# A kernel of four graph layers: its loop over pairs of samples is written out, with every wait on a constant

## Chip, core and metric

The kernel runs on one core of a Trainium2 chip. The metric is the device time of one execution in microseconds (us), as a median of several runs. One more execution was recorded by the hardware profiler; all rows below are of that one. A core has engines that run side by side, each with an instruction queue of its own: TensorE (PE; its weight loads are shown as PEld), VectorE (DVE), ScalarE (ACT), GpSimd (POOL) and SyncE (SP). They meet only through semaphores.

## What is computed

`x` has 32 samples of 256 rows and 512 columns. Each of four layers normalises the rows of `x`, takes the positive part, computes a graph layer of it and adds that to `x`. `adj` is one 256 by 256 matrix for all samples, and no sample needs another.

```python
h = jnp.maximum(_layernorm(x), 0.0)
x = x + _L0_gnn_ref(h, wq, wk, adj, bm)        # attention over the 512 columns, then adj
h = jnp.maximum(_layernorm(x), 0.0)
x = x + _L1_gnn_ref(h, adj, W_lang, W_grav, W_V, W_O, ...)   # two kernels of rows, mixed
h = jnp.maximum(_layernorm(x), 0.0)
x = x + _L2_gnn_ref(h, adj, adj, bias)         # (adj * adj) applied to h
h = jnp.maximum(_layernorm(x), 0.0)
x = x + _L3_gnn_ref(h, adj, W_lang, W_grav, W_V, W_O, ...)   # as layer 1, other weights
```

## The kernel before

The samples go in 16 pairs. One sample of a pair uses the buffers with names in `_a` and the PSUM banks `bank_a`, the other those in `_b`. Each engine has a list of steps in a table `ORDER`, written by hand, with the parts `head`, `loop` and `tail`. A step such as `B0OT` is: sample b of the newer pair, layer 0, step `OT`; a small letter means the pair before. So two pairs are in flight at any time, and one trip of the loop holds the first part of one pair's work and the rest of the pair before.

The function `run` writes such a list for one engine. The head is written with pair 1 as the newer one, the loop is a hardware loop of that engine over pairs 2 to 15, and the tail ends the last pair. Every engine has its own loop of 14 trips: it jumps back 13 times, and no barrier stands at a jump. A wait is for a semaphore to reach `sample * per + n`. In head and tail this is a constant; in the loop `sample` is a register, and a register instruction works the number out ahead of the wait.

At the seam between two trips these steps matter. The list of PE ends with `B0AT3` (attention, lines 533, 534, 537), `B0OT` (turns the attention's result of sample b, line 549, once it has been scaled) and `A2S` (lines 679 and 478), and then begins again with `A0QA` (line 478, inputs `wqk_h`, `wqk_l`). The scaling that `B0OT` waits for stands at the start of DVE's next trip: DVE's list begins

```python
A0BS0 A0BS1 a1Y0 a1Y1 A0ST a2BS0 a2BS1 a2ST A0N a2N b0RS b0OM0 b0OM1 ...
```

`A0BS` is line 918 on `xin_a`, `a1Y` line 1095 on `xs_a`, `ST` lines 924 to 928, `A0N` and `a2N` line 942, `b0RS` line 988 and `b0OM` line 993 (`tmp_b`) and, on ACT, line 800. The last step of DVE's list is `b3Y1`, line 1095 on `xs_b`.

Of the kernel before, what the change touches and what calls it, by code (L numbers as in the profile page):

```python
# [163 lines left out]
def build(nc, x, adj, wq, wk, bm, w_lang1, w_grav1, w_v1, w_o1, gate1, sigma1, bias2,  # L164
# [3 lines left out]
    PAIRS = B // 2  # L168
# [3 lines left out]
    with ExitStack() as ctx:  # L172
# [249 lines left out]
        def run(eng, name, steps):  # L422


            def write(part, i):
                for step in ORDER[name][part].split():
                    number = int(step[-1]) if step[-1].isdigit() else 0
                    do = steps[step[2:].rstrip("0123456789")]
                    do(int(step[0] in "Bb"), i - int(step[0].islower()), int(step[1]), number)

            write("head", 1)
            with eng.Fori(2, PAIRS) as i:
                write("loop", i)
            write("tail", PAIRS)

# [2 lines left out]
        @block.sync  # L438
        def _(sp):
            def load(s, j, layer, n):  # L440

                if later(j):
                    sp.wait_ge(x1_done[s], x1_done.at(j, 0))
                sp.dma_start(xin[s][:], x_dram[2 * j + s]).then_inc(xin_landed[s], 16)

            def load_small(s, j, layer, n):
                with nc.allow_non_contiguous_dma(reason="a few small vectors"):
                    sp.dma_start(adj_sb[:], adj.rearrange("(t p) m -> p t m", p=P)).then_inc(c_landed, 16)
                    sp.dma_start(wqk_f[:, :, 0], wq.rearrange("(t p) -> p t", p=P)).then_inc(c_landed, 16)
                    sp.dma_start(wqk_f[:, :, 1], wk.rearrange("(t p) -> p t", p=P)).then_inc(c_landed, 16)  # L450
                    sp.dma_start(bm_col[:], bm.rearrange("(t p) -> p t", p=P)).then_inc(c_landed, 16)
                    sp.dma_start(bias_row[:], bias2.partition_broadcast(P)).then_inc(c_landed, 16)
                    for k, a in enumerate((gate1, gate3, sigma1, sigma3)):
                        sp.dma_start(gl[:, k:k + 1], a.to_broadcast((P, 1))).then_inc(c_landed, 16)

            def load_matrix(s, j, job, n):
                if job >= 4:

                    sp.wait_ge(w_lo, splits(min(job - 3, 4)) if job < 6 else splits(4))
                w = JOBS[job][0].rearrange("(t p) n -> p t n", p=P)  # L460
                for half in range(2):
                    sp.dma_start(staging[job % 4][half], w[:, 2 * half:2 * half + 2, :]).then_inc(w_landed[job % 4], 16)

            run(sp, "load", {"X": load, "C": load_small, "M": load_matrix})

        @block.tensor
        def _(pe):
# [267 lines left out]
            def matrix_product(s, j, job, dt):  # L735
# [4 lines left out]
                for kt in range(DT):  # L740
# [3 lines left out]
                mm.then_inc(tile_ps, 1)  # L744

            run(pe, "pe", {"AD": adj_turn, "MR": max_rows, "TU": matrix_turn, "PR": matrix_product, "SQ": matrix_square,
                           "QA": q_k_columns, "AH": adj_h, "QK": q_k_rows, "AT": attend, "OT": turn_out, "T": turn,
                           "L": project("lang"), "G": project("grav"), "GL": gram("lang"), "GG": gram("grav"),
# [4 lines left out]
        def _(act):  # L753
# [138 lines left out]
            def matrix_hi(s, j, job, n):  # L892
# [3 lines left out]
                for dt in range(DT):  # L896
                    d0, src = (dt * P, square_f) if how == "square" else (0, product_f)
                    act.activation(weight[name[:-1], int(name[-1])][0][:, dt, d0:N], src[dt // 2][:, dt % 2, d0:N],
                                   ACT.Copy, scale=s_of(name)).then_inc(w_hi, 1)

            run(act, "act", {"EX": gate_exp, "AD": adj_split_hi, "CO": matrix_copy, "HI": matrix_hi,
                             "H": h_hi, "AH": adj_h_hi, "QK": q_k, "UV": u_v, "EV": exp_v, "EH": e_hi, "OM": out_even,
                             "AT": attended, "T": turned_hi, "L": project_hi("lang"), "G": project_hi("grav"),
# [379 lines left out]
```

## Time and profile before

| | |
|---|---|
| median of 3 runs | 2093.49 us (2093.05 to 2095.7) |
| the profiled execution, its own time | 2090.38 us |
| its span, first to last instruction | 2088.6 us |
| busy PE, DVE, ACT, POOL | 1954.6, 1591.7, 953.5, 150.3 us |
| mean granted clock of TensorE | 0.982 of full speed |

Busy time of PE is modelled at the end of each matmul, so a busy share near one doesn't mean that it works at its peak. An engine's idle time is named with what ended it; "issue" stands where the profile shows nothing that it waited for.

### The profile page before, as it was taken

How to read it: one execution, taken by the hardware profiler on the slowest of the kernel's cores; microseconds unless marked ns; L12 is line 12 of the kernel's file. 1: busy time of each engine (PE TensorE's matmuls, PEld its weight loads, DVE VectorE, ACT ScalarE, POOL GpSimd, SP SyncE). 2: the span in 40 equal slices, each digit the busy share in tenths (PEclk: the TensorE clock that was granted, in tenths of full speed). 3: DMA queues.
4: the chain of work that ended last, by engine and by line, in shares of the span. 5: the costliest groups of instructions: out<-in, count | busy, mean ns of one | idle time of the engine just before them, and what ended most of it. 6: DMA issues, size and time to landing. Idle time of an engine off the chain costs nothing.

```text
span 2088.6 us, 38883 instructions
## 1 busy us (share of the span) xinstructions
PE 1954.6 (94%) x14796; PEld 1436.8 (69%) x14796; DVE 1591.7 (76%) x4411; ACT 953.5 (46%) x1866; POOL 150.3 (7%) x206
## 2 busy tenths in 40 slices
PE   6879999999999999999999999999999899999997
PEld 3457777677776767777676777767677776767764
DVE  3367888787878878787887878788787877878765
ACT  2354544445444444544444454444445444444532
POOL 0000000000000000000000000000000000000000
PEclk8899999999999999999999999999999999999999
DMA  4100000000000000000000000000000000000000
GB/s 151 41 11 11 21 21 21 21 12 11 22 21 22 21 21 12 11 22 21 22 21 20 14 11 22 21 22 21 22 12 11 22 21 22 21 21 13 1 11 20
DMA packets 23786, 45.41 MB, mean 22 GB/s; under 512 B 2704, under 2 KB 2960, under 8 KB 23568
## 3 DMA queue, kind: packets, MB, share of 16 engines
q1 hardware_dynamic: 14864, 25.70, 3.6%
q10 hardware_dynamic: 8704, 16.78, 2.1%
q8 instruction: 140, 2.29, 0.4%
q14 instruction: 78, 0.64, 0.1%
HBM read 25.70 MB, written 16.78 MB: 20 GB/s over the span
## 4 chain that ended last, share of the span: by engine, by line
issue 44%; PE 31%; DVE 16%; POOL 4%; ACT 4%; DMA 0%; SPq 0%; POOLq 0%; DVEq 0%
PE bank_a L478 14%; PE bank_b L478 7%; PE bank_b L722 2%; PE bank_b L741 2%; PE bank_a L645 1%; DVE stats_b L918 1%; POOL rstd_a L1226 1%; DVE t_ln_a L942 1%; POOL rstd_b L1226 1%; DVE stats_a L918 1%; DVE xs_a L1001 1%; PE bank_b L549 1%; DVE hT_a L1005 1%; DVE t_ln_b L942 1%; DVE PTl_b L959 1%
## 5 line engine op out<-in xcount | busy, mean ns | idle before, releaser
L645 PE MATMUL bank_b<-w_vo_h,hT_b 128*128 128x512 f16 x512 | 168.0, 379 | 0.0
L645 PE MATMUL bank_a<-w_vo_h,hT_a 128*128 128x512 f16 x512 | 168.0, 379 | 0.0
L478 PE MATMUL bank_a<-hT_a,w_grav_h 128*128 128x256 f16 x640 | 113.4, 273 | 6.9 <-ACT hT_a L810 6.6
L478 PE MATMUL bank_b<-hT_b,w_grav_h 128*128 128x256 f16 x640 | 112.4, 275 | 3.7 <-DVE hT_b L1005 1.9
L478 PE MATMUL bank_b<-hT_b,w_lang_h 128*128 128x256 f16 x640 | 112.6, 273 | 0.0
L478 PE MATMUL bank_a<-hT_a,w_lang_h 128*128 128x256 f16 x640 | 112.3, 273 | 0.0
L645 PE MATMUL bank_a<-w_vo_l,hT_a 128*128 128x512 f16 x256 | 97.1, 379 | 0.0
L645 PE MATMUL bank_b<-w_vo_l,hT_b 128*128 128x512 f16 x256 | 97.1, 379 | 0.0
L478 PE MATMUL bank_a<-hT_a,zl_a 128*128 128x256 f16 x768 | 89.1, 273 | 0.0
L478 PE MATMUL bank_a<-hT_a,zg_a 128*128 128x256 f16 x768 | 89.1, 273 | 0.0
L478 PE MATMUL bank_b<-hT_b,zg_b 128*128 128x256 f16 x768 | 89.1, 273 | 0.0
L478 PE MATMUL bank_b<-hT_b,zl_b 128*128 128x256 f16 x768 | 89.1, 273 | 0.0
L757 ACT ACTIVATE h_a<-tmp_a 128x512 f16<-128x512 f32 x32 | 20.0, 628 | 146.8 <-DVE tmp_a L942 146.8
L645 PEld LDWEIGHTS bank_b<-w_vo_h,hT_b 128*128 128x128 f16 x512 | 50.1, 98 | 51.1
L645 PEld LDWEIGHTS bank_a<-w_vo_h,hT_a 128*128 128x128 f16 x512 | 50.1, 98 | 51.0
L478 PE MATMUL bank_b<-vh_b,zl_b 128*128 128x512 f16 x256 | 81.4, 379 | 2.4 <-DVE zg_b L1083 2.4
L478 PE MATMUL bank_a<-vh_a,zl_a 128*128 128x512 f16 x256 | 81.4, 379 | 0.1
L478 PEld LDWEIGHTS bank_b<-hT_b,zg_b 128*128 128x128 f16 x768 | 75.1, 98 | 9.0
L478 PEld LDWEIGHTS bank_a<-hT_a,zg_a 128*128 128x128 f16 x768 | 75.1, 98 | 8.8
L478 PEld LDWEIGHTS bank_b<-hT_b,zl_b 128*128 128x128 f16 x768 | 75.1, 98 | 8.5
L478 PEld LDWEIGHTS bank_a<-hT_a,zl_a 128*128 128x128 f16 x768 | 75.1, 98 | 8.6
L478 PEld LDWEIGHTS bank_a<-hT_a,w_grav_h 128*128 128x128 f16 x640 | 61.3, 98 | 21.0 <-ACT hT_a L810 9.9
(313 smaller groups left out, 5368.5 us busy)
## 6 DMA issues: line engine op xcount, KB each, us to landing
xin_a<-in_x SPq DMA_DIRECT2D x16, 512.0 KB, 3.2
xin_b<-in_x SPq DMA_DIRECT2D x16, 512.0 KB, 3.2
out<-xs_a ACTq DMA_DIRECT2D x16, 512.0 KB, 2.8
out<-xs_b ACTq DMA_DIRECT2D x16, 512.0 KB, 2.8
E_b<-in_L_gnn_W_lang SPq DMA_DIRECT2D x4, 512.0 KB, 5.8
t_ln_b<-in_L_gnn_W_grav SPq DMA_DIRECT2D x2, 512.0 KB, 6.2
KK_b<-in_L_gnn_W_grav SPq DMA_DIRECT2D x2, 512.0 KB, 6.8
r_b<-in_L_gnn_W_O SPq DMA_DIRECT2D x2, 512.0 KB, 6.6
```

Of the source, the lines that this page charges most:

```text
L478: mm = pe.matmul(to, left(a, t), right(b, t), start=start and n == 0, stop=stop and n == len(sums) - 1, skip_group_check=shared)
L549: mm = pe.transpose(bank[s][ot][:, mt * P:(mt + 1) * P], om[s][:, mt, ot * P:(ot + 1) * P], ident[:])
L645: mm = pe.matmul(bank[s][1 + half][:], hT[s][a][:, dt, half * P:(half + 1) * P], w[b][:, dt, :], start=dt == 0 and a == b, stop=dt == DT - ...
L722: mm = pe.matmul(tile_bank(job * DT + dt)[:, 0:(DT - dt) * P], w[:, dt * P:(dt + 1) * P], w[:, dt * P:N], start=kt == 0, stop=kt == DT - 1)
L741: mm = pe.matmul(tile_bank(job * DT + dt)[:], staging[job % 4][kt // 2][:, kt % 2, dt * P:(dt + 1) * P], wo_t[kt], start=kt == 0, stop=kt ...
L757: act.activation(h0[s][0][:, ct, :], t_ln0[s][:, ct, :], ACT.Relu).then_inc(h0h_done[s], 1)
L918: a = dve.bn_stats(stats[s][:, f, ct, :], (xin if f else xs)[s][:, ct, :])
L942: dve.tensor_scalar((t_ln0 if f else t_ln)[s][:, ct, :], (xin if f else xs)[s][:, ct, :], mv[s][:, f, ct, 0:1], rstd[s][:, f, ct:ct + 1], ...
L959: dve.scalar_tensor_tensor(PT[s][1][:, 2 * b:2 * b + 2, :], rows, PT_SCALE / H_SCALE, PT[s][0][:, 2 * b:2 * b + 2, 0:C], ALU.mult, ALU.sub ...
L1001: dve.tensor_tensor(xs[s][:, ot, :], orl[s][:, ot, :], xin[s][:, ot, :], ALU.add).then_inc(x1_done[s], 1)
L1005: dve.scalar_tensor_tensor(hT[s][1][:, 2 * b:2 * b + 2, :], bank[s][b][:], 0.0, hT[s][0][:, 2 * b:2 * b + 2, :], ALU.max, ALU.subtract).th ...
L1226: pool.tensor_tensor(rstd[s][:, 0, :], var_in[s][:, 0, :], minus_half[:], ALU.pow).then_inc(rstd_done[s], 1)
```

## The change

The hardware loop becomes a loop of the program that writes the kernel: the 14 trips stand one behind the other in each engine's list, in the same order of steps, with the pair's number as a constant.

```diff
             write("head", 1)
-            with eng.Fori(2, PAIRS) as i:
+            for i in range(2, PAIRS):
                 write("loop", i)
             write("tail", PAIRS)
```

In the list of DVE before, this is the end of a trip and, behind the dots, the start of the next one (REGISTER_ALU and ISA are the register instructions; `xs_b`, `xs_a` are the samples, `stats_a` the row statistics).

```order
L1083 SCALAR_TENSOR_TENSOR zg_a<-bank_a,vh_a 128x512
L1095 SCALAR_TENSOR_TENSOR xs_b<-bank_b,v_unscale,xs_b 128x512 x2
L432 REGISTER_ALU
L432 COMPARE_AND_BRANCH
...
L432 ISA
L918 BN_STATS stats_a<-xin_a 128x6 x2
L152 ISA
L1094 ISA
L1095 SCALAR_TENSOR_TENSOR xs_a<-bank_a,v_unscale,xs_a 128x512
L1094 REGISTER_ALU
L1095 SCALAR_TENSOR_TENSOR xs_a<-bank_a,v_unscale,xs_a 128x512
L924 COPY carry_a<-stats_a 128x1
```

The same place of DVE's list after the change:

```order
L1083 SCALAR_TENSOR_TENSOR zg_a<-bank_a,vh_a 128x512
L1095 SCALAR_TENSOR_TENSOR xs_b<-bank_b,v_unscale,xs_b 128x512 x2
L918 BN_STATS stats_a<-xin_a 128x6 x2
L1095 SCALAR_TENSOR_TENSOR xs_a<-bank_a,v_unscale,xs_a 128x512 x2
L924 COPY carry_a<-stats_a 128x1
```

The jump and the register instructions are gone, and the engine's own instructions follow each other as before. In one trip of DVE's list 68 rows are register instructions.

In the list of PE before, this is the end of a trip (step `A2S`) and, behind the dots, the start of the next (`A0QA`).

```order
L478 MATMUL bank_a<-h_a,adj_l 128x512
L478 MATMUL bank_a<-h_a,adj_h 128x512 x4
L432 REGISTER_ALU
L432 COMPARE_AND_BRANCH
...
L432 ISA
L489 ISA
L478 MATMUL bank_a<-wqk_h,h_a 128x2
L478 MATMUL bank_a<-wqk_l,h_a 128x2
```

The same place of PE's list after the change:

```order
L478 MATMUL bank_a<-h_a,adj_l 128x512
L478 MATMUL bank_a<-h_a,adj_h 128x512 x4
L478 MATMUL bank_a<-wqk_h,h_a 128x2
L478 MATMUL bank_a<-wqk_l,h_a 128x2
L478 MATMUL bank_a<-wqk_h,h_a 128x2
```

Here too the matmuls now follow each other directly. The lists of ACT, POOL and SP lose their jumps and register instructions in the same way.

## Rows read from the trace of the kernel before

**Rows 1.** The page's first lines: span, and each engine's busy time.

```profile
span 2088.6 us, 38883 instructions
PE 1954.6 (94%) x14796; PEld 1436.8 (69%) x14796; DVE 1591.7 (76%) x4411; ACT 953.5 (46%) x1866; POOL 150.3 (7%) x206
```

**Rows 2.** Waits of the span: who for whom, us in all, times, longest.

```profile
ACT h_a L757 <- DVE tmp_a L942: 146.8, 14, 10.8
...
PE bank_b L549 <- DVE tmp_b L993: 43.3, 15, 3.3
...
DVE stats_a L918 <- issue: 27.7, 13, 2.3
...
PE bank_a L478 <- issue: 4.7, 4, 1.2
```

**Rows 3.** Line 432, by sequencer: duration in ns (min/median/max), first and last start.

```profile
L432 DVEq ALU_OP  x14: 40/40/40, 400.6 to 1984.8; - x14
L432 DVEq COMPARE_BRANCH  x14: 59/72/72, 400.7 to 1984.9; - x14
...
L432 ACTq COMPARE_BRANCH  x14: 40/45/59, 402.3 to 1986.4; - x14
...
L432 PEldq COMPARE_BRANCH  x14: 83/3350/3799, 413.3 to 1995.0; - x14
```

**Rows 4.** Timeline of DVE at a jump: start, us, instruction, idle before it.

```profile
525.50 1.29 DVE L918 BATCH_NORM_STATS2 stats_a<-xin_a 128x6 f32<-128x512 f32 x2 [2.17 <-issue]
...
532.79 0.86 DVE L993 TENSOR_SCALAR tmp_b<-bank_b,rs_b 128x256 f32<-128x256 f32 x2
```

**Rows 5.** Timeline of DVE where the head runs into the loop.

```profile
283.45 1.27 DVE L918 BATCH_NORM_STATS2 stats_a<-xin_a 128x6 f32<-128x512 f32 x2
...
290.73 0.86 DVE L993 TENSOR_SCALAR tmp_b<-bank_b,rs_b 128x256 f32<-128x256 f32 x2
```

**Rows 6.** Timeline of PE: the head's end, then a jump, then a later jump.

```profile
291.35 1.07 PE L549 MATMUL bank_b<-ident,tmp_b 128*128 128x128 f32 x8 [0.97 <-DVE tmp_b L993]
...
533.40 1.94 PE L549 MATMUL bank_b<-ident,tmp_b 128*128 128x128 f32 x8 [3.23 <-DVE tmp_b L993]
...
782.52 0.17 PE L478 MATMUL bank_a<-wqk_h,h_a 128*128 128x2 f16 x1 [1.21 <-issue]
```

**Rows 7.** The 13 jumps: from PE's last L537 group to its first L478 with wqk_h.

```profile
core 0: us, PE busy (x) PEld busy (x) DVE busy (x) ACT busy (x) POOL busy (x), PEclk, DMA share, GB/s
...
529.57:538.79 9.22, 5.99 (x28) 3.52 (x26) 8.64 (x23) 4.49 (x8) 0.94 (x1) 0.81 0.06 9
...
773.55:782.52 8.97, 4.69 (x29) 2.50 (x26) 8.74 (x26) 4.38 (x8) 0.94 (x1) 1.00 0.09 29
...
sum 120.16, PE 74.09 PEld 39.79 DVE 115.54 ACT 57.54 POOL 12.42; mean PE 5.70 PEld 3.06 DVE 8.89 ACT 4.43 POOL 0.96
```

**Rows 8.** The same stretch where no jump stands: into the loop, and in the head.

```profile
289.78:295.27 5.49, 4.52 (x28) 2.59 (x26) 5.49 (x15) 3.75 (x7) 0.00 (x0) 1.00 0.00 0
170.58:176.64 6.06, 4.70 (x29) 2.50 (x27) 5.99 (x19) 4.36 (x8) 0.69 (x1) 1.00 0.00 0
```

**Rows 9.** What lies between: the loop's first 13 trips without the stretches above.

```profile
295.27:407.85 112.58, 111.03 (x886) 83.92 (x885) 89.17 (x248) 53.05 (x104) 8.32 (x11) 1.00 0.06 20
...
sum 1464.12, PE 1443.25 PEld 1091.46 DVE 1146.45 ACT 689.61 POOL 108.08; mean PE 111.02 PEld 83.96 DVE 88.19 ACT 53.05 POOL 8.31
```

**Rows 10.** Timeline of DVE in the head, on constants.

```profile
227.98 1.28 DVE L918 BATCH_NORM_STATS2 stats_b<-xs_b 128x6 f32<-128x512 f32 x2
...
229.63 0.17 DVE L928 TENSOR_SCALAR var_in_b<-mv_b 128x2 f32<-128x2 f32 x1
```

**Rows 11.** Timeline of DVE in the loop, the same four instructions on registers.

```profile
589.94 1.27 DVE L918 BATCH_NORM_STATS2 stats_b<-xs_b 128x6 f32<-128x512 f32 x2
...
591.59 0.17 DVE L928 TENSOR_SCALAR var_in_b<-mv_b 128x2 f32<-128x2 f32 x1
```

**Rows 12.** The page's DMA queues that bring instructions: packets, MB, share.

```profile
q8 instruction: 140, 2.29, 0.4%
q14 instruction: 78, 0.64, 0.1%
```

## The prediction

> **What bounds the kernel now.** I read the page first: PE is busy for 1954.6 of 2088.6 us, DVE for 1591.7 [rows 1]. So the question is where PE stands still. The list of waits answers it: PE's largest wait for an engine, apart from the preparation, is that of line 549 for DVE's `tmp_b`, 43.3 us in 15 times, and the only wait of DVE that the profile can explain by nothing is that of line 918 on `stats_a`, 27.7 us in 13 times [rows 2]. Thirteen is the number of jumps. I then looked at the branch instructions themselves, at the timelines of DVE and PE around one jump, and at the one place where the same steps meet without a jump: where the head runs into the loop's first trip. The first trip is entered by falling through, with the same steps ahead and behind, and it already waits on registers. It is a picture of the seam that the change makes 13 times more.
>
> **The seam, step by step.** At a jump DVE idles 2.17 us ahead of line 918 [rows 4]; over all jumps 27.7 / 13 = 2.13 us [rows 2]. From there to `tmp_b` DVE needs 532.79 - 525.50 = 7.29 us with a jump and 290.73 - 283.45 = 7.28 us without [rows 4, 5]: this chain of DVE is back to back either way, so the hole ahead of it arrives whole at its end. PE waits there for `tmp_b`: 3.23 us at the jump, 0.97 us without, a difference of 2.26 us [rows 6]. That is the first part of the gain.
>
> The second part is on PE behind that wait. [...] In the jump at 773.55 the clock stays at 1.00, and instead PE waits 1.21 us for nothing that is shown ahead of the first matmul of `A0QA` [rows 6, 7]. That is PE's own jump: its branch takes 3350 ns at the median [rows 3]. PE's sequencer reaches the branch while the matmuls of `B0OT` and `A2S` are still queued; they cover most of it at full clock and all of it at half clock. So one jump costs PE either the clock or the rest of its branch.
>
> I need not price these apart, since both are in one stretch: from PE's last group of line 537 to its first matmul with `wqk_h`. The 13 stretches with a jump sum to 120.16 us, 9.24 us each [rows 7]; the one at the loop's entrance takes 5.49 us [rows 8]. The term is 120.16 - 13 x 5.49 = 48.8 us, or 3.75 us a jump, of which 2.2 are DVE's hole and 1.5 are clock or branch on PE.
>
> **Bounds of that term.** The seam inside the head, whose orders differ a little, takes 6.06 us [rows 8]. With it the term would be 120.16 - 13 x 6.06 = 41.4 us. I take 5.49, since there the orders on both sides are the loop's own.
>
> **The other jumps.** ACT's branch takes 45 ns [rows 3], and ACT then waits up to 10.8 us for DVE's `tmp_a` [rows 2], which covers whatever its jump costs and comes about 2.2 us earlier now. POOL and SP have no wait ended by "issue" in that list, and none of its lines names their jumps as what ended a wait. I cost these three at nothing; without that cover ACT's jump could cost at most what DVE's does, and DVE's chain, not ACT, would then still be the later one.
>
> **The register instructions.** DVE executes one in 40 ns [rows 3], and one trip has 68 of them, 68 x 0.04 = 2.7 us. All of that would count only if DVE's sequencer never ran ahead. It does: from line 918 to line 928, the same four instructions take 229.63 - 227.98 = 1.65 us on constants and 591.59 - 589.94 = 1.65 us on registers [rows 10, 11]. From above, the gain is bounded by what PE idles in the bodies of the trips at all, 1464.12 - 1443.25 = 20.9 us [rows 9]; from below by nothing, or by a loss of a few ns where a plain wait replaces a register instruction that carried one. I take nothing, by rows 10 and 11, which are the nearest, and let the range hold 4 us of gain.
>
> **The longer program.** What is added is program text alone. The instruction queues brought 140 packets of 2.29 / 140 = 0.016 MB and 78 of 0.64 / 78 = 0.008 MB [rows 12], for a loop as for straight text, since each trip was fetched anew. I cost the fetch at nothing: inside the bodies, which are straight text already, DVE shows no unexplained wait, all 13 of its kind being at the jumps [rows 2].
>
> **Which rule for a jump.** The branch instruction of DVE lasts 72 ns, that of ACT 45 ns, but PE's lasts 3350 ns and DVE stands idle 2.17 us behind its short one [rows 3, 4]. By the rows a jump is its instruction and a hole behind it or in it. [...]
>
> **Sum.** The profiled execution's own time is 2090.38 us, 1.8 us over its span, and 3.1 us under the median of the runs. 2090.38 - 48.8 = 2041.6 us for such an execution, and 2093.49 - 48.8 = **2044.7 us** for the median of runs, 2.3% less.
>
> **Rivals.**
> The gain comes in part: another wait takes its place. [...] If only DVE's part or only PE's came, the time would be 2093.5 - 13 x 2.2 = 2065 or 2093.5 - 13 x 1.5 = 2074 us.
>
> The change doesn't do what it says: the holes are not the jumps' but belong to the fetch of text at these places, or a jump costs no more than its instructions. DVE would gain 13 x (0.072 + 0.040) = 1.5 us, and the time would be 2092.0 us, the same. For it: the short branch of DVE. Against it: the entrance to the loop has the same text and no hole [rows 5].
>
> Slower: straight text starves PE. [...] The larger packets come 140 / 2088.6 x 112.6 = 7.5 to a trip's body, some 98 in 13 trips. Each would have to cost PE (48.8 + 4.2) / 98 = 0.54 us before the kernel became slower by over 0.2%, to 2098 us. Against it: PE idles 20.9 / 13 = 1.6 us in a body for all reasons together, 0.21 us for each such packet [rows 9].
>
> **How the numbers follow.** 0.2%, about 4 us, is what a measurement of this kernel can tell from no change. I give the full gain 0.86, with a range of its own from 2038 to 2053: the high end is the head's seam (2093.5 - 41.4 = 2052.1), the low end 2041.6 with 4 us for the registers taken off. A part of the gain gets 0.08 (2055 to 2085), no change 0.04, slower 0.02. Faster is 0.86 + 0.08 = 0.94. The first range already leaves out less than 2 in 10, so it is the one that I give.
>
> **What would show it.** In the changed profile the wait of line 918 for "issue" is gone; line 549 waits about 1.0 us for `tmp_b` at every seam, some 15 us in all; the stretch from line 537 to `wqk_h` takes 5.3 to 5.7 us with a clock of 1.00; and the bodies keep their 112.5 us. Wrong would be a body that grows, a wait for "issue" that turns up at changing places of DVE or PE, or a clock that still falls behind line 549.

## The result, and the profile after

The written-out loop takes 2038.05 us (median of 4 runs, 2036.65 to 2038.82) where the kernel before takes 2093.34 us beside it: a ratio of 0.9733, 95% interval [0.9716, 0.975]. The gain is 55.3 us; I had forecast 48.8 us and 2044.7 us. Two more measurements gave 2036.03 us (ratio 0.9721 [0.9704, 0.9738]) and 2038.34 us (0.9717 [0.97, 0.9734]). So the time lies at the low end of my range of 2038 to 2053 us, on it or up to 2 us beyond. Taken as ratios, all three lie below that end, which is 2038 / 2093.49 = 0.9735. The mechanism held; the size of its terms did not.

The page of the profiled execution (own time 2036.65 us, granted clock 0.991): span, busy times, instruction queues. They answer to [rows 1] and [rows 12].

```profile
span 2034.9 us, 36910 instructions
PE 1936.1 (95%) x14764; PEld 1430.7 (70%) x14796; DVE 1588.7 (78%) x4411; ACT 953.6 (47%) x1866; POOL 149.6 (7%) x206
...
q8 instruction: 117, 1.92, 0.4%
q14 instruction: 54, 0.44, 0.1%
```

PE's work is the same (the weight loads are x14796 in both; some matmul records are missing here), but its busy time is 18.5 us shorter. At the lower clock, 0.50 of full speed from 533.40 to 535.34 us of the kernel before, the eight matmuls of line 549 took 1.94 us where they take 1.06 us now, and fewer run at that clock. Both queues brought fewer packets, 23 and 24, although the program is longer.

The list of waits, for [rows 2]. DVE's wait for "issue" of 27.7 us is gone, and no other one of DVE stands in its place. PE's wait for `tmp_b` is down from 43.3 to 12.9 us.

```profile
ACT h_a L757 <- DVE tmp_a L942: 115.7, 14, 8.3
...
PE bank_b L549 <- DVE tmp_b L993: 12.9, 16, 0.9
```

The timelines of DVE and of PE at the seam that answers to the jump at 529.57 [rows 4, 6]:

```profile
515.03 1.41 DVE L1095 SCALAR_TENSOR_TENSOR xs_b<-bank_b,v_unscale,xs_b 128x512 f32<-128x512 f32 x2 [0.84 <-PE bank_b L478]
516.36 1.27 DVE L918 BATCH_NORM_STATS2 stats_a<-xin_a 128x6 f32<-128x512 f32 x2
517.69 1.41 DVE L1095 SCALAR_TENSOR_TENSOR xs_a<-bank_a,v_unscale,xs_a 128x512 f32<-128x512 f32 x2
...
523.47 0.86 DVE L993 TENSOR_SCALAR tmp_b<-bank_b,rs_b 128x256 f32<-128x256 f32 x2
```

```profile
524.09 1.06 PE L549 MATMUL bank_b<-ident,tmp_b 128*128 128x128 f32 x8 [0.81 <-DVE tmp_b L993]
...
528.01 0.17 PE L478 MATMUL bank_a<-wqk_h,h_a 128*128 128x2 f16 x1
```

`xs_b` and `stats_a` now follow each other without a hole. From line 918 to `tmp_b` DVE takes 523.47 - 516.36 = 7.11 us, where it took 7.28 or 7.29 with a register ahead of each wait [rows 4, 5]. PE waits 0.81 us, its eight matmuls of line 549 take 1.06 us, and nothing stands idle ahead of `wqk_h`.

The 13 seams in windows, cut as in [rows 7], with the same columns: the first, and the sum.

```profile
404.97:410.29 5.32, 4.46 (x27) 2.59 (x26) 5.32 (x15) 3.75 (x7) 0.00 (x0) 1.00 0.01 2
...
sum 69.30, PE 58.15 PEld 33.64 DVE 69.30 ACT 48.75 POOL 0.00; mean PE 4.47 PEld 2.59 DVE 5.33 ACT 3.75 POOL 0.00
```

And the 13 bodies between them, as in [rows 9]:

```profile
1705.97:1818.43 112.46, 110.94 (x884) 84.01 (x884) 91.44 (x255) 53.72 (x105) 9.22 (x12) 1.00 0.06 20
sum 1461.88, PE 1441.67 PEld 1092.31 DVE 1188.08 ACT 698.46 POOL 119.79; mean PE 110.90 PEld 84.02 DVE 91.39 ACT 53.73 POOL 9.21
```

The account between the two profiled executions: own time 2090.38 - 2036.65 = 53.7 us. The seams gave 120.16 - 69.30 = 50.9, the bodies 1464.12 - 1461.88 = 2.2, together 53.1. The clock is 1.00 in all 13 seams, where nine had 0.81 or 0.82 [rows 7]. DVE is busy through the whole seam, 69.30 of 69.30 us, and the wait of about 0.8 us for its `tmp_b` is nearly all of PE's idle time there, (69.30 - 58.15) / 13 = 0.86 us.

### The profile page after: what moved, and what is told of

Read it like the earlier page. It is cut to its first block, busy times and chain, and to the rows that moved or that the text cites. A ratio compares the mean times of both kernels' runs of the same rounds, so it can differ in the third digit from the quotient of the medians.

```text
span 2034.9 us, 36910 instructions
## 1 busy us (share of the span) xinstructions
PE 1936.1 (95%) x14764; PEld 1430.7 (70%) x14796; DVE 1588.7 (78%) x4411; ACT 953.6 (47%) x1866; POOL 149.6 (7%) x206
## 4 chain that ended last, share of the span: by engine, by line
PE 65%; DVE 26%; issue 3%; ACT 3%; POOL 2%; DMA 0%; ACTq 0%; SPq 0%; DVEq 0%; POOLq 0%
PE bank_b L478 20%; PE bank_a L478 19%; PE bank_b L645 7%; PE bank_a L645 7%; DVE stats_a L918 3%; DVE xs_a L1095 2%; DVE xs_b L1095 2%; DVE stats_b L918 2%; PE bank_b L722 2%; PE bank_b L741 2%; DVE t_ln_b L942 2%; DVE t_ln_a L942 1%; PE bank_a L620 1%; PE bank_b L620 1%; POOL rstd_a L1226 1%
## 5 line engine op out<-in xcount | busy, mean ns | idle before, releaser
L478 PE MATMUL bank_a<-hT_a,w_grav_h 128*128 128x256 f16 x640 | 113.4, 273 | 6.6 <-ACT hT_a L810 6.6
L478 PE MATMUL bank_b<-hT_b,w_grav_h 128*128 128x256 f16 x640 | 112.7, 275 | 1.9 <-ACT hT_b L810 1.5
L478 PE MATMUL bank_b<-hT_b,w_lang_h 128*128 128x256 f16 x640 | 112.6, 273 | 0.0
L478 PE MATMUL bank_a<-hT_a,w_lang_h 128*128 128x256 f16 x640 | 112.3, 273 | 0.0
L478 PE MATMUL bank_a<-hT_a,zg_a 128*128 128x256 f16 x768 | 89.1, 273 | 0.0
L478 PE MATMUL bank_b<-hT_b,zg_b 128*128 128x256 f16 x768 | 89.1, 273 | 0.0
L478 PE MATMUL bank_a<-hT_a,zl_a 128*128 128x256 f16 x768 | 89.1, 273 | 0.0
L478 PE MATMUL bank_b<-hT_b,zl_b 128*128 128x256 f16 x768 | 89.1, 273 | 0.0
L478 PE MATMUL bank_b<-vh_b,zl_b 128*128 128x512 f16 x256 | 81.4, 379 | 2.4 <-DVE zg_b L1083 2.4
L478 PE MATMUL bank_a<-vh_a,zl_a 128*128 128x512 f16 x256 | 81.4, 379 | 0.1
L478 PEld LDWEIGHTS bank_b<-hT_b,zg_b 128*128 128x128 f16 x768 | 75.1, 98 | 8.9
L478 PEld LDWEIGHTS bank_a<-hT_a,zg_a 128*128 128x128 f16 x768 | 75.2, 98 | 8.7
L478 PEld LDWEIGHTS bank_a<-hT_a,zl_a 128*128 128x128 f16 x768 | 75.2, 98 | 8.5
L478 PEld LDWEIGHTS bank_b<-hT_b,zl_b 128*128 128x128 f16 x768 | 75.1, 98 | 8.6
L478 PEld LDWEIGHTS bank_a<-hT_a,w_grav_h 128*128 128x128 f16 x640 | 61.3, 98 | 20.3 <-ACT hT_a L810 9.9
L478 PE MATMUL bank_b<-hT_b,w_grav_l 128*128 128x256 f16 x320 | 74.6, 275 | 0.0
```

The costliest lines, as they stand in the source:

```text
L478: mm = pe.matmul(to, left(a, t), right(b, t), start=start and n == 0, stop=stop and n == len(sums) - 1, skip_group_check=shared)
```

## The experiments

The theory: what is gained is the holes that the jumps of DVE and PE leave at the seam, with the clock that falls behind them. The rivals: the register instructions are the gain; the jumps of the other engines are; or the holes belong to the fetch of text at these places, with or without a jump. A seam and a body are cut in every kernel as in [rows 7, 9]; three of the expectations (65.0, 67.4 and near 116 us of seams) count them with other bounds, so their sums are not those printed here. Added lines of code shift the line numbers by 1 to 6: line 918 is L921 or L922 below, line 549 is L553, line 432 is L433. Each ratio is to the kernel before as measured beside it; its median was 2093.34 to 2099.09 us on these occasions, so ratios compare better than times.

**No jump, registers kept.** The loop is written out, but the pair's number is put into a register, so that every wait still computes its value.

```diff
-            with eng.Fori(2, PAIRS) as i:
-                write("loop", i)
+            from concourse.bass import OrderedEngineSet
+            pair = nc.alloc_registers(f"pair_{name}", engines=OrderedEngineSet([eng.engine]))
+            for i in range(2, PAIRS):
+                nc.regs_mov(pair, i)
+                write("loop", nc.snap(pair, min_val=2, max_val=PAIRS - 1))
```

> The 14 trips are written out and nothing jumps, but each trip first moves the pair's number into a register and its waits are computed from that, as in the loop: the same register instructions, no jump. If the jumps are the whole gain and the registers cost only a little at the seam (the loop's entrance with registers took 5.49 us, the seams of the changed kernel on constants take 5.33), the seams take 5.5 us, PE waits 1.0 to 1.1 us at line 549, the clock stays at 1.00, and the time is 2040 to 2042 us. If the registers cost nothing at all: 2038. If the registers, not the jumps, had been the cost: near 2093.

> The written-out kernel with registers once more. The first time it was 9.1 us slower than the changed kernel, 4.8 us of them in the seams and bodies, the rest ahead of the loop (first matmul of A0QA at 88.5 instead of 86.0 us) and in the tail (101.2 instead of 99.1 us), where the text is the same in both. If the registers themselves reach those ends, it is 2045 us again, with 88 to 89 us ahead of the loop. If the ends vary from one execution to the next with the place where the clock falls, the seams again sum to 67.4 us and the bodies to about 1581, but the ends are elsewhere, and the time lies between 2039 and 2046 us.

Measured: 2045.09 us (2043.4 to 2045.8), ratio 0.9763 [0.9745, 0.978], which is 3 us above the 2040 to 2042 us that I had expected; and, again on another occasion and another chip, 2041.24 us (2039.42 to 2041.53), 0.9733 [0.9719, 0.9748]. The sums of the 13 seams and of the 13 bodies in the second one's profile:

```profile
sum 71.71, PE 58.17 PEld 33.64 DVE 71.60 ACT 48.94 POOL 0.07; mean PE 4.47 PEld 2.59 DVE 5.51 ACT 3.76 POOL 0.01
...
sum 1463.80, PE 1442.79 PEld 1091.56 DVE 1184.34 ACT 698.39 POOL 120.66; mean PE 110.98 PEld 83.97 DVE 91.10 ACT 53.72 POOL 9.28
```

The jumps alone are worth 120.16 - 71.71 = 48.5 us at the seams, almost what my term said (48.8). The seams are 2.4 us longer than those of the change, the bodies 1.9 us. Twelve of the seams take 5.48 or 5.49 us, 0.16 more than in the change; one takes 5.84, and the same one takes 5.83 in the first profile, so 0.35 of the 2.4 us belongs to that place alone. For the 0.16 us the timeline of DVE shows the reason:

```profile
515.82 1.28 DVE L921 BATCH_NORM_STATS2 stats_a<-xin_a 128x6 f32<-128x512 f32 x2
517.24 1.41 DVE L1098 SCALAR_TENSOR_TENSOR xs_a<-bank_a,v_unscale,xs_a 128x512 f32<-128x512 f32 x2
...
523.09 0.86 DVE L996 TENSOR_SCALAR tmp_b<-bank_b,rs_b 128x256 f32<-128x256 f32 x2
```

From the statistics of `xin_a` to `a1Y` are 1.42 us, 1.33 in the change; to `tmp_b` 7.27, against 7.11. The registers cost 0.16 us of this chain, 0.09 of it at `a1Y`, whose wait they compute; over 13 seams that is 2.1 us.

**Only PE and DVE written out**, and each of the two alone. The other engines keep their loops and jumps.

```diff
-            with eng.Fori(2, PAIRS) as i:
-                write("loop", i)
+            if name in ("pe", "dve"):      # or ("dve",), or ("pe",)
+                for i in range(2, PAIRS):
+                    write("loop", i)
+            else:
+                with eng.Fori(2, PAIRS) as i:
+                    write("loop", i)
```

> Written out on PE and DVE alone; ACT, POOL and SP keep their loops with jumps and registers. If only the jumps of PE and DVE lie on the path, the time is that of the changed kernel, 2037 to 2040 us. If the jumps of ACT, POOL or SP carry a part of the gain, it is above 2042 us, and a wait for ACT or POOL stands at the seam.

> Written out on DVE alone; PE and the others jump. DVE's hole of 2.2 us goes, PE waits about 1.1 us at line 549 and the clock stays at 1.00, but then PE's own branch of 3.3 us is covered by full-clock matmuls only and about 1.3 us of it show ahead of the first matmul with wqk_h, at every one of the 13 jumps. Seam 1.1 + 5.3 + 0.3 = 6.7 us, time about 2058 to 2062 us. If PE's branch hid behind the queue by itself: 2040. If the two parts simply added (2.2 of 3.75 us): 2064.

> Written out on PE alone; DVE and the others jump. DVE's hole stays, so PE waits about 3.4 us for DVE at line 549 at every jump; PE's own branch is gone. If the clock then falls behind that wait as often as in the kernel before (9 of 13), a seam takes 3.5 + 5.1 = 8.5 us and the time is about 2088 us; if it falls at every seam, 2093 to 2096, no gain at all; if PE's branch were the whole second part whatever the clock does, 3.5 + 3.9 = 7.4 us a seam and 2073.

Both: 2035.91 us (2035.28 to 2040.44), ratio 0.9725 [0.9706, 0.9745], the same as the change beside it (2036.03), with the same seams:

```profile
sum 69.25, PE 58.83 PEld 33.60 DVE 69.25 ACT 48.76 POOL 0.00; mean PE 4.53 PEld 2.58 DVE 5.33 ACT 3.75 POOL 0.00
```

The jumps of ACT, POOL and SP cost nothing that shows. In the trace of the kernel before they also have no hole to hide: the next register instruction starts 0.22, 0.12 and 0.12 us (medians) behind the end of their branch, and 2.85 us behind DVE's (part of that beside DVE's last row).

DVE alone: 2061.04 us (2057.12 to 2063.92), 0.9839 [0.9816, 0.9863]. Its waits, and its seams (the last, and the sum):

```profile
PE bank_a L482 <- issue: 17.5, 13, 1.6
...
PE bank_b L553 <- DVE tmp_b L997: 12.9, 16, 0.9
```

```profile
1840.70:1847.54 6.84, 4.70 (x29) 2.50 (x26) 6.77 (x20) 3.75 (x7) 0.00 (x0) 1.00 0.11 38
sum 88.89, PE 61.00 PEld 32.45 DVE 88.17 ACT 48.70 POOL 0.02; mean PE 4.69 PEld 2.50 DVE 6.78 ACT 3.75 POOL 0.00
```

DVE's hole is gone, the wait for `tmp_b` is short, the clock is 1.00 at every seam, and in its place PE stands 17.5 / 13 = 1.35 us behind its own branch: 88.89 - 69.30 = 19.6 us, 1.51 a jump. Behind one of these 13 waits, of 1.38 us, the clock fell in the body that follows (0.50 of full speed from 892.5 to 894.5); the other 12 bodies take 112.48 to 112.94 us:

```profile
890.50:1004.64 114.14, 112.62 (x884) 85.08 (x885) 89.85 (x250) 53.68 (x105) 9.20 (x12) 0.99 0.05 17
```

PE alone: 2081.4 us (2077.63 to 2092.26), 0.9931 [0.9907, 0.9955]. Its waits, then two of its seams and the sum:

```profile
PE bank_b L553 <- DVE tmp_b L997: 43.5, 16, 3.4
DVE stats_a L922 <- issue: 27.2, 13, 2.3
```

```profile
525.72:535.00 9.28, 6.17 (x28) 3.02 (x27) 9.00 (x27) 4.38 (x8) 0.95 (x1) 0.82 0.07 15
647.47:655.06 7.59, 4.47 (x27) 2.59 (x26) 7.40 (x22) 4.37 (x8) 0.94 (x1) 1.00 0.00 0
...
sum 110.92, PE 68.75 PEld 37.28 DVE 107.12 ACT 56.99 POOL 12.96; mean PE 5.29 PEld 2.87 DVE 8.24 ACT 4.38 POOL 1.00
```

DVE's hole stays. Seven seams keep the clock and take 7.59 to 7.70 us, 2.3 more than in the change: the hole alone. At the other six the clock falls and they take 9.27 to 10.55 us. The five of them with a clock of 0.82 take 9.27 to 9.58 us, the six jumps of before with that clock 9.32 to 9.56, though PE has no branch here. So in those jumps the branch lay beside slower matmuls; PE's four waits for "issue" of before [rows 2] are as many as its four jumps at full clock.

So the parts don't add. At the seams DVE alone gives 120.16 - 88.89 = 31.3 us and PE alone 9.2, in sum 40.5; both give 50.9. This is from one profile of each, and the sums depend on how often the clock fell, 9 times before and 6 with PE alone; a second profile of the kernel before, below, has 5.2 us more in its seams. While DVE's hole stays, taking PE's branch away gains only where the clock doesn't fall.

**The loop with a hint.** The jump and the registers stay; one more instruction stands at the start of each trip, which the trace names BRANCH_PREFETCH_HINT (31 ns on PE's sequencer and 39 ns on DVE's, medians of 14). The trace shows nothing of how it works; what goes with it are the rows below.

```diff
-            with eng.Fori(2, PAIRS) as i:
+            with nc.Fori(2, PAIRS, engines=OrderedEngineSet([eng.engine]), hint_back_edge=True) as i:
```

> [...] If what a jump costs is the fetch of the text behind it, the holes of DVE and PE go and the time is that of the written-out kernel with registers, 2045 us, the branch on PE taking about 0.1 us instead of 3.3. If the hole is the jump's own, whatever was fetched, it stays at 2090 to 2095.

Measured: 2043.74 us (2039.45 to 2045.41), 0.9734 [0.9715, 0.9754]; as a ratio that can't be told from the change. The loop's line by sequencer (columns as in [rows 3]), its instruction queues and the sums of its seams and bodies:

```profile
L433 DVEq COMPARE_BRANCH  x14: 55/61/94, 397.7 to 1931.0; - x14
...
L433 PEldq COMPARE_BRANCH  x14: 80/216/252, 408.0 to 1941.1; - x14
```

```profile
q8 instruction: 23, 0.38, 0.1%
q14 instruction: 13, 0.11, 0.0%
```

```profile
sum 71.34, PE 58.16 PEld 33.60 DVE 71.34 ACT 48.69 POOL 0.00; mean PE 4.47 PEld 2.58 DVE 5.49 ACT 3.75 POOL 0.00
...
sum 1462.17, PE 1441.65 PEld 1091.34 DVE 1184.35 ACT 697.82 POOL 120.45; mean PE 110.90 PEld 83.95 DVE 91.10 ACT 53.68 POOL 9.27
```

PE's branch takes 216 ns instead of 3350, no hole stands behind DVE's, and the seams are those of the kernel with registers and no jump. Here a jump as such is nearly free: the seams take 71.34 us with it and 71.71 us without. What costs goes with the packets: the queues brought 23 and 13 where they had brought 140 and 78 [rows 12], that is 9 and 5 fewer for each of 13 jumps.

One hole is left, behind the loop. In the tail DVE stands 2.32 us for "issue":

```profile
1979.24 0.23 DVE L1037 TENSOR_SCALAR nrm_b<-dgl_b,norm_floor 128x2 f32<-128x2 f32 x1 [2.32 <-issue]
```

PE waits 2.5 us in this tail for POOL's `rsl_b`, which waits for that row, and 0.2 us in the change; the stretch behind the last seam takes 103.56 us against 99.45 in the change's profile from the same chip. That is 4.1 of the 7.0 us between the two spans. What DVE waited for there the profile doesn't show.

**Half of the jumps.** Two pairs in one trip: 6 jumps instead of 13.

```diff
-            with eng.Fori(2, PAIRS) as i:
-                write("loop", i)
+            with eng.Fori(0, (PAIRS - 2) // 2) as t:
+                write("loop", t * 2 + 2)
+                write("loop", t * 2 + 3)
```

> Two pairs in one trip: 7 trips, 6 jumps instead of 13, waits on registers. If each jump costs the same 3.7 us, the time is the written-out kernel with registers, 2045, plus 6 x 3.7 = 2067 us. If the number of jumps didn't matter but the loop as such (registers, the loads' addresses): 2093.

Measured: 2069.25 us (2064.78 to 2072.15), 0.9855 [0.9834, 0.9877]. Two of its seams, without and with a jump, and the sum:

```profile
404.49:409.91 5.42, 4.46 (x27) 2.58 (x26) 5.42 (x15) 3.75 (x7) 0.00 (x0) 1.00 0.01 3
522.38:532.04 9.66, 6.14 (x28) 3.47 (x26) 9.01 (x27) 4.49 (x8) 0.95 (x1) 0.82 0.06 20
...
sum 98.39, PE 68.66 PEld 38.25 DVE 94.43 ACT 52.96 POOL 8.07; mean PE 5.28 PEld 2.94 DVE 7.26 ACT 4.07 POOL 0.62
```

The seven seams without a jump take 5.42 to 5.44 us in the very same program in which the six with one take 9.66 to 10.63. The holes stand at the jumps, not at these steps.

**DVE's jump elsewhere.** DVE's loop alone is turned, so that it begins at another step; what it leaves out is written ahead of it and behind it, and it jumps 12 times. `do_all` is `write` for a list of steps. In one kernel it begins at the first `a3T0`, a step ahead of which DVE waits for ACT anyway; in the other at `b0RS`, in the middle of the busy chain that leads to `tmp_b`.

```diff
+            head, loop, tail = (ORDER[name][part].split() for part in ("head", "loop", "tail"))
+            cut = loop.index("a3T0") if name == "dve" else 0      # or "b0RS"
+            do_all(head, 1)
+            do_all(loop[:cut], 2)
+            with eng.Fori(2, PAIRS - int(cut > 0)) as i:
+                do_all(loop[cut:], i)
+                do_all(loop[:cut], i + int(cut > 0))
+            if cut:
+                do_all(loop[cut:], PAIRS - 1)
+            do_all(tail, PAIRS)
```

> DVE's loop alone is turned round: its trip now begins at the first half of step T of layer 3, sample a, where DVE stood idle for 2.3 us waiting for ACT anyway; every step keeps its place in DVE's order, and DVE makes 12 jumps there instead of 13 at the seam. All else loops as before. If the place of a jump decides what it costs, DVE's hole now lies inside that idle time, PE waits about 1.2 us at line 549, and what is left is PE's own branch at full clock: as with DVE written out (2061) plus 2 to 3 us for DVE's registers, 2062 to 2066. If a jump of DVE costs 2.2 us wherever it stands: 2090 or more.

> DVE's loop alone begins at b0RS, ten steps later, so that its 12 jumps stand in the middle of the chain that leads to tmp_b, where DVE has no idle time; all other loops are as before. In the run with DVE's loop begun at a3T0 the row after the jump came 0.24 us behind the branch instead of 2.9, and queue 14 brought 16 instruction packets instead of 78. Theory one, a jump of DVE is harmless only where DVE stands idle anyway: here the hole of 2.1 us is back, 78 packets or so, PE waits 3.2 us for tmp_b at 12 seams, and the time is that of before, 2092 to 2097 us. Theory two, the loop's place in the program's text decides whether a trip's text is brought anew, and idle time has no part in it: no hole, some 16 packets, a seam of 6.7 to 7.0 us as with DVE alone written out, and 2060 to 2068 us. Theory three, a hole at a busy place, but the fetch is partly under way: something between, 2070 to 2085 us.

At `a3T0`: 2064.54 us (2061.8 to 2069.33), 0.9845 [0.9825, 0.9864]. At `b0RS`: 2096.32 us (2092.41 to 2100.32), 1.0 [0.9986, 1.0013]. First the row behind the jump at `a3T0`, and that kernel's queue 14 and seams; then the same of the one at `b0RS`.

```profile
546.26 0.69 DVE L1011 SCALAR_TENSOR_TENSOR hT_a<-bank_a,hT_a 128x512 f16<-128x512 f32 x1 [2.29 <-ACT hT_a L816]
```

```profile
q14 instruction: 16, 0.13, 0.0%
```

```profile
sum 90.64, PE 60.30 PEld 32.38 DVE 89.95 ACT 48.70 POOL 0.04; mean PE 4.64 PEld 2.49 DVE 6.92 ACT 3.75 POOL 0.00
```

```profile
529.54 0.48 DVE L994 RECIPROCAL rs_b<-bank_b 128x1 f32<-128x1 f32 x4 [1.98 <-issue]
```

```profile
q14 instruction: 75, 0.61, 0.1%
```

```profile
sum 122.04, PE 74.81 PEld 40.38 DVE 92.81 ACT 50.62 POOL 1.37; mean PE 5.75 PEld 3.11 DVE 7.14 ACT 3.89 POOL 0.11
```

In the busy chain the hole is back, nothing is gained, and the packets are back as well. At the idle wait the kernel runs as with DVE alone written out, but not for the reason that I had: no hole is hidden there, there is none. From the end of DVE's branch to its next register instruction the trace has 0.24 us (median), 2.85 in the kernel before and 2.8 at `b0RS`, and queue 14 brought 16 packets: the trips' text was not brought anew. Whether that comes from the idle time or from where this loop lies in the program is not settled; no kernel was tried that moves one of them alone.

**The two kernels again**, to see how much one profiled execution tells.

> The changed kernel once more, unaltered, beside the others on one chip: 2037 to 2039 us. What it tells is how far the stretch ahead of the loop differs between executions: first matmul of A0QA with bank_a at 86.7 us here earlier, at 89.3 us in the kernel before. If that stretch varies by itself, it is anywhere between 86 and 90 us again; if the change makes it shorter, 86.7 us.

> The changed kernel a third time, beside it. Seams 65.0 us and bodies 1578.7 to 1578.9 us again in either case; 2035.5 to 2039 us. If the ends vary by execution, its first matmul of A0QA and its tail need not be those of the two executions before (86.7 and 86.0; 98.4 and 99.1).

> The kernel before, for a second profile of it: seams near 116 us with the clock falling at some 9 of 13, bodies near 1581 us. If the ends vary by execution, the first matmul of A0QA is not at 89.3 us and the tail not 96.3 us.

The change: 2036.03 (2035.69 to 2036.39) and 2038.34 us (2033.66 to 2039.17), with seams of 69.28 us in both profiles. The kernel before: 2095.46 us (2094.01 to 2100.51), 0.9997 [0.9987, 1.0007] to itself. In its second profile (own time 2094.6 us) one of the 13 jumps, and the sum:

```profile
1138.64:1149.31 10.67, 7.28 (x28) 3.94 (x27) 9.43 (x28) 4.49 (x8) 1.64 (x2) 0.68 0.16 51
...
sum 125.39, PE 77.44 PEld 42.24 DVE 118.11 ACT 57.80 POOL 14.53; mean PE 5.96 PEld 3.25 DVE 9.09 ACT 4.45 POOL 1.12
```

The same jumps cost 125.39 - 120.16 = 5.2 us more. Ten of them show a lower clock, where nine did, and three of these have 0.67 or 0.68, which the first profile never showed; over all 13 PE was busy 77.44 - 74.09 = 3.4 us longer.

## Why the prediction was right, and where it fell short

**Right.** What bounds the kernel, DVE's hole (2.13 us a jump; the seams of PE alone that keep the clock are 2.3 us longer than the change's), PE's part (1.5; 1.51 measured with DVE alone written out), that the clock does not fall any more, and that the seam at the loop's entrance is the seam to come: 13 x 5.49 = 71.4 us forecast for waits on registers, 71.7 measured with exactly those. The jumps of ACT, POOL and SP cost nothing, as put, though not because a wait covers them: they have no hole. The rivals are out: the clock is 1.00 at each seam, the change does something, and the bodies did not grow. One half of the second rival was true all the same: with the hint a jump costs hardly more than its instructions. The price that I set on "only DVE's part" was 2065 us, measured 2061.04; on "only PE's", 2074, measured 2081.4. There the picture of two parts that add was too simple, since PE's part exists only while the clock stays.

**Short by 6.7 us**, since the register instructions stood in the sum at nothing and the seam's term was taken from one profile. Between the two profiled executions the gain is 53.7 us, 4.9 more than 48.8: 120.16 - 69.30 - 48.8 = 2.1 at the seams, 2.2 in the bodies and 0.6 outside both. The other 1.7 us is that the profiled execution lay 3.1 us under the median before and 1.4 us under it after. The steps that failed:

*"I take nothing" for the register instructions.* They cost 2.0 to 2.4 us at the seams (71.34 or 71.71 - 69.30), in the hinted loop and in both profiles of the written-out kernel with registers. I had compared the wrong rows: the four instructions of [rows 10, 11] hold no wait that a register computes inside a busy chain. The chain from line 918 to `tmp_b` holds one at `a1Y`, and there a plain row against a register row would have shown 0.09 us more.

In the bodies the sums differ from the change's by 1.7 and 1.9 us (written out with registers) and by 0.3 us (hinted loop). Single trips tell why. Most bodies take 112.38 to 112.40 us in the change's first profile and 112.45 to 112.48 in the hinted loop, 0.08 apart, which over 13 is 1.0 us for the registers. But straight text has longer trips at fixed places: the same two take 112.61 to 112.75 us in all three profiles of the change, and in both written-out profiles with registers one takes 113.1. The hinted loop has none such behind its first trip. What lengthens them was not found. A usual trip and a long one of the change, then the hinted loop's trip in the long one's place:

```profile
881.25:993.64 112.39, 110.87 (x885) 84.02 (x884) 91.38 (x255) 53.72 (x105) 9.21 (x12) 1.00 0.06 20
1116.92:1229.67 112.75, 110.94 (x884) 84.06 (x884) 91.38 (x255) 53.72 (x105) 9.22 (x12) 1.00 0.07 20
```

```profile
1117.97:1230.44 112.47, 110.90 (x885) 83.97 (x884) 91.11 (x255) 53.68 (x105) 9.26 (x12) 1.00 0.05 19
```

So the registers cost about 3 us in all, and the long trips of the straight text take 1461.88 - 13 x 112.39 = 0.8 us of it back. I let the range hold 4 us for this, on its low end, which is where the time fell.

*"I need not price these apart, since both are in one stretch."* The stretch from line 537 to `wqk_h` does not hold all that the holes cost. With registers and jumps kept but no holes, the hinted loop's bodies are 1464.12 - 1462.17 = 2.0 us shorter than those of before.

*"2093.49 - 48.8 = 2044.7 us for the median of runs."* The profiled execution was 3.1 us under the median of runs, and I left those 3.1 us in the changed kernel. They can sit in what the change removes: the second profile of before, 4.2 us longer than the first, has 5.2 us more in its jumps and less elsewhere. With its sum the seam term is 125.39 - 13 x 5.49 = 54.0 us. The bounds of the term should have held such a spread: it rests on nine falls of the clock, and the second profile has ten, three of them deeper.

*"For a loop as for straight text, since each trip was fetched anew."* Wrong as a count, harmless for the sum. Straight text needs 117 and 54 packets, the loop 140 and 78. A jump made the queues bring 9 and 5 packets. In these runs no loop has a hole at its jumps where its packets are few (23 in q8; 13 and 16 in q14), and each of PE and DVE has one where they are many (140 in q8; 75 and 78 in q14).

With the hint a branch lasts 61 ns on DVE and 216 ns on PE, without it 72 and 3350 ns.

**Open.** The ends of the program, ahead of the first matmul of `A0QA` and behind the last seam, differ between profiles of one kernel, with the clock. In the two profiles of the kernel without jumps but with registers, the windows of both ends:

```profile
0.00:88.52 88.52, 63.33 (x187) 35.06 (x187) 33.93 (x101) 24.31 (x59) 3.69 (x16) 0.88 0.34 113
1942.57:2044.06 101.49, 82.53 (x540) 55.26 (x537) 56.19 (x159) 28.38 (x56) 4.82 (x7) 0.93 0.03 11
```

```profile
0.00:85.62 85.62, 60.45 (x187) 33.97 (x187) 33.94 (x101) 24.21 (x59) 3.70 (x16) 0.94 0.34 117
1939.88:2037.98 98.10, 79.01 (x538) 54.04 (x537) 56.22 (x159) 28.41 (x56) 4.84 (x7) 0.97 0.03 12
```

6.3 us between two executions of one kernel, all of it where the clock differs. They were taken on two chips, and all five runs of the first (2043.4 to 2045.8 us) lie above all five of the second; the change, on the same two chips, has 185.41 and 184.53 us in these windows. Why the clock falls more in one than in the other was not found, so a difference of a few us between these kernels' medians can't be split further. No version ran clearly faster than the change: with PE and DVE alone written out the time is the same.

## What to carry to other kernels

Look at every loop's jump for what stands behind it on its engine, and count the instruction packets: the jumps that cost time here, on PE and DVE, are those that brought text anew (140 and 78 packets, 23 and 13 with the hint). PE's cost nothing where slower matmuls covered its branch, and writing out these two engines was the whole gain. A seam that the program already passes once without a jump is a measurement of the change before it is made. And where a term rests on holes that also drop the clock, take its size from more than one execution.

## What the runs showed that I had not expected

A hint at the start of a trip makes the jump all but free without writing anything out: PE's branch from 3350 to 216 ns, 23 and 13 instruction packets instead of 140 and 78, a ratio of 0.9734. A jump of the same engine in the same loop cost 2.1 us at one step and nothing at another, with 75 packets and 16. Two stalls at one place gave 50.9 us when both were removed and 31.3 and 9.2 us each alone, by one profile of each. And in the kernels without DVE's hole the clock was 1.00 at every seam, behind waits of PE of 0.8 to 1.3 us ahead of line 549. Behind the wait ahead of `wqk_h`, 1.35 us in the mean with DVE alone written out, it fell once in 13 times. At the waits of about 3.1 to 3.4 us it fell at some seams and stayed at others of the same kernel.
